# Spreading the first pair's output, residual sum and router logits over five scan steps, and reordering the turn of the pairs

### What is the reference?

```python
# attention-like part: a selective scan (state space model) over 4 sequences of 256 steps, 256 channels, 16 states
x_dbl = einsum(x_proj_w, u);  dt_lo, Bm, Cm = split(x_dbl)           # u: gated convolution of the context
delta = softplus(dt_proj_w @ dt_lo + dt_proj_b);  A = -exp(A_log)
state = state * exp(delta_t * A) + (delta_t * u_t) * B_t              # for every t, 16 states a channel
y_t = sum over states of state * C_t
y = (y + D * u) * silu(z)                                             # z = layernorm(x)
x = x + swapaxes(y)                                                   # x1 below
# mixture of experts, 8 experts, top 2 of 1024 tokens
h = layernorm(x);  logits = 30 * tanh(h @ w_gate / 30);  probs = softmax(logits)
mask = top 2 of probs
out = x + sum over e of (silu(h @ w1[e]) * (h @ w3[e])) @ w2[e] * (probs * mask)[:, e]
```

### Which lines change?

The first pair's y is turned, copied and added to x, and its router logits are computed in two parts, within steps 10 to 14 of the scans; the results pass through banks 6 and 7, and ScalarE copies them out before the next rows of C are written there. GpSimd makes the first pair's x1 and sum of logits. The second pair's logits are split into a part of x, ahead of the last sums, and a part of y, and they go to bank 3. GpSimd finishes the second pair's delta one step earlier for each half. At the turn, rows of B and C are sent ahead of sums that stood before them, and the gate of the first pair's y and the opening of banks 0 and 1 move from step 8 to step 9. The order of ScalarE's table loads behind the scans is changed. In the diff, new tiles and semaphores are left out (`x_logits` and `raw_logits` are 128 x 4 x 8; `zn` is reused for the copy of y).

```diff
             load_expert(E - 3)
-            sp.wait_ge(s_state, PAIRS * N2 * ET)
-            sp.wait_ge(s_prod, PAIRS * N2 * ET)
-            sp.wait_ge(s_gz, PAIRS)
...
                 sp.dma_start(opened_rows[:, g * TT:(g + 1) * TT], xs[:, g * TT:(g + 1) * TT]).then_inc(s_acci[g], 16)
+                if g == 0:
+                    sp.wait_ge(s_state, PAIRS * N2 * ET)
+                    sp.wait_ge(s_prod, PAIRS * N2 * ET)
+                    sp.wait_ge(s_gz, PAIRS)
...
+            def sum_logits_of_first_pair():
+                pool.wait_ge(s_lgc, 2)
+                pool.tensor_tensor(raw_logits[:], raw_logits[:], x_logits[:], ALU.add).then_inc(s_raw, 1)
+            def add_x1_of_first_pair():
+                pool.wait_ge(s_xtt, 1)
+                pool.wait_ge(s_zn, TT)
+                pool.wait_ge(s_ytc, 1)
+                for b in range(2):
+                    pool.tensor_tensor(xs[:, 2 * b:2 * b + 2], xs[:, 2 * b:2 * b + 2], zn[:, 2 * b:2 * b + 2], ALU.add).then_inc(s_x1, 1)
...
                             pool.tensor_tensor(prod[:, et], states[par][et], c_rows[:, par], ALU.mult).then_inc(s_prod, 1)
+                            if n2 == N2 + 5 and et == 0:
+                                add_x1_of_first_pair()
...
                                 max_plus_ln(et)
+                            finish_delta(0)
                         if n2 == 6:
-                            finish_delta(0)
+                            finish_delta(1)
                         if n2 == 7:
-                            finish_delta(1)
                             gate_z(0)
-                        if n2 == N2 + 5:
+                        if n2 == N2 + 6:
+                            sum_logits_of_first_pair()
+                        if n2 == N2 + 3:
...
                                 softplus_max(1, et)
-                        if n2 in (N2 + 5, N2 + 7):
-                            x_columns((n2 - N2 - 5) // 2)
-                        if n2 in (1, 2, N2 + 5, N2 + 7):
+                        if n2 in (N2 + 3, N2 + 7):
+                            x_columns((n2 - N2 - 3) // 4)
+                        if n2 == N2 + 4:
+                            act.wait_ge(s_lgx, 1)
+                            act.activation(x_logits[:].rearrange("p t e -> p (t e)"), ps[:, 6, 0:TT * E], ACT.Copy).then_inc(s_lgc, 1)
+                        if n2 == N2 + 5:
+                            act.wait_ge(s_yt, 2)
+                            act.wait_ge(s_gz, PAIRS)
+                            act.activation(zn.rearrange("p t l -> p (t l)"), ps[:, 6:8].rearrange("p b c -> p (b c)"),
+                                           ACT.Copy).then_inc(s_ytc, 1)
+                        if n2 == N2 + 6:
+                            act.wait_ge(s_lg, 1)
+                            act.activation(raw_logits[:].rearrange("p t e -> p (t e)"), ps[:, 6, 0:TT * E], ACT.Copy).then_inc(s_lgc, 1)
+                        if n2 in (1, 2) or n2 >= N2 + 3:
...
                             split_bc()
-                        if n2 in (5, N2 + 2):
+                        if n2 in (5, N2 + 1):
                             z_norm(p)
-                        if n2 in (6, N2 + 3):
+                        if n2 in (6, N2 + 2):
...
             second_root(0)
+            load_table(ACT.Tanh, 1)
...
             second_root(1)
+            act.wait_ge(s_seed, 2)
...
-                pe.wait_ge(s_yg, ET * (p + 1))
-                for t in range(TT):
-                    b, half = t // 2, t % 2
-                    for et in range(ET):
-                        mm = pe.transpose(ps[:, (2, 4)[p] + b, half * DI + et * P:half * DI + (et + 1) * P],
+                for et in range(ET):
+                    pe.wait_ge(s_yg, ET * p + et + 1)
+                    for t in range(TT):
+                        b, half = t // 2, t % 2
+                        mm = pe.transpose(ps[:, (6, 4)[p] + b, half * DI + et * P:half * DI + (et + 1) * P],
                                           yg[:, p * ET + et, b, half * P:(half + 1) * P], ident[:])
-                    if half:
-                        mm.then_inc(s_yt, 1)
+                        if et == ET - 1 and half:
+                            mm.then_inc(s_yt, 1)
...
-                def logits(g, bank):
+                def logits_of_x(g, bank, alone):
+                    for t in range(g * TT, (g + 1) * TT):
+                        for k in range(HK):
+                            mm = pe.matmul(ps[:, bank, t * E:(t + 1) * E], x_t[k][:, t * P:(t + 1) * P], wgc[:, k],
+                                           start=(t == g * TT and k == 0), stop=(alone and k == HK - 1), skip_group_check=True)
+                    if alone:
+                        mm.then_inc(s_lgx, 1)
+                def logits_of_y(g, bank, alone):
...
                         b, half = t % TT // 2, t % 2
-                        for k in range(HK):
-                            pe.matmul(ps[:, bank, t * E:(t + 1) * E], x_t[k][:, t * P:(t + 1) * P], wgc[:, k],
-                                      start=(k == 0), stop=False)
...
                             mm = pe.matmul(ps[:, bank, t * E:(t + 1) * E], yg[:, g * ET + et, b, half * P:(half + 1) * P],
-                                           wgc[:, et], start=False, stop=(et == ET - 1))
+                                           wgc[:, et], start=(alone and t == g * TT and et == 0), stop=(et == ET - 1),
+                                           skip_group_check=True)
...
                         if last and par and p == PAIRS - 1:
-                            pe.wait_ge(s_crow, n2 + 1)
-                            pe.wait_ge(s_xtc, HK * TG)
-                            logits(0, 7)
...
                             pe.wait_ge(s_state, ET * n2 + 1)
-                            turn_y(0)
+                            pe.wait_ge(s_xtc, HK * TG)
+                            logits_of_x(1, 3, False)
...
                                 dt_proj(1)
-                            elif n2 in (N2 + 4, N2 + 6):
-                                turn_x((n2 - N2 - 4) // 2)
+                            elif n2 in (N2 + 2, N2 + 6):
+                                turn_x((n2 - N2 - 2) // 4)
+                            elif n2 == N2 + 3:
+                                pe.wait_ge(s_xtc, HK)
+                                logits_of_x(0, 6, True)
+                            elif n2 == N2 + 4:
+                                turn_y(0)
+                            elif n2 == N2 + 5:
+                                logits_of_y(0, 6, True)
...
                                 broadcast_c(*following)
-                            if n2:
+                            if n2 == N2 - 1:
+                                sum_products(n2 - 1, 0)
+                            elif n2 == N2 + 1:
+                                pe.wait_ge(s_yg, ET)
+                                add_skip(1, True)
+                                sum_products(n2 - 1, 0)
+                            elif n2:
...
                             broadcast_b(*following, 1)
+                            if n2 in (N2 - 1, N2 + 1):
+                                sum_products(n2 - 1, 1)
...
                                 broadcast_c(*following)
-                            if n2 in (N2 + 4, N2 + 6):
-                                pe.wait_ge(s_xtc, HK * (n2 - N2 - 2) // 2)
+                            if n2 in (N2 + 2, N2 + 6):
+                                pe.wait_ge(s_xtc, HK * ((n2 - N2 + 2) // 4))
                                 broadcast_c(*following)
-                            if n2 == N2:
-                                pe.wait_ge(s_yg, ET)
-                                add_skip(1, True)
-                            sum_products(n2, 0)
+                            if n2 == N2 + 3:
+                                pe.wait_ge(s_lgc, 1)
+                                broadcast_c(*following)
+                            if n2 == N2 + 4:
+                                pe.wait_ge(s_ytc, 1)
+                                broadcast_c(*following)
+                            if n2 == N2 + 5:
+                                pe.wait_ge(s_lgc, 2)
+                                broadcast_c(*following)
+                            if n2 not in (N2 - 2, N2):
+                                sum_products(n2, 0)
...
+            pe.wait_ge(s_state, PAIRS * N2 * ET)
             turn_y(1)
-            logits(1, 6)
+            logits_of_y(1, 3, False)
...
-            def gate_y(p):
+            def gate_y(p, et):
                 dve.wait_ge(s_gz, p + 1)
-                for et in range(ET):
-                    dve.wait_ge(s_sum, (p + 1) * N2 * ET)
-                    dve.scalar_tensor_tensor(yg[:, p * ET + et], ps[:, et].rearrange("p (b l) -> p b l", b=2), 0.5,
-                                             gz[:, p, :, et], ALU.mult, ALU.mult).then_inc(s_yg, 1)
+                dve.wait_ge(s_sum, (p + 1) * N2 * ET - (ET - 1 - et))
```

(57 more changed lines are left out.)

### What does the profiler show before the change?

One profiled execution on the slowest core, in us unless ns is written; L12 is line 12 of the kernel. 1 busy time (PEld: TensorE's weight loads), 2 busy tenths in 40 slices (PEclk: granted clock), 3 DMA queues, 4 the chain that ended last, 5 costly groups with the idle time before them and its releaser, 6 DMA issues.

```text
span 327.0 us, 3180 instructions
## 1 busy us (share of the span) xinstructions
PE 273.6 (84%) x933; PEld 144.7 (44%) x933; DVE 191.9 (59%) x300; ACT 137.4 (42%) x226; POOL 170.8 (52%) x142
## 2 busy tenths in 40 slices
PE   6999598777859977799711999999999999999981
PEld 2433142322323323365710456656565665656641
DVE  1559899999959999995878333324233242322410
ACT  1369487999343875551720022131221313213130
POOL 8249548789995876882003204435333563543331
PEclk9989799999796999997655699999999999999997
DMA  7200997000023000001395102322352423242222
GB/s 225 97 0 0 327 376 264 0 0 0 0 84 109 2 0 0 0 3 65 89 338 182 48 1 34 56 41 39 60 160 34 64 41 58 33 61 36 27 24 31
DMA packets 18160, 24.59 MB, mean 75 GB/s; under 512 B 2152, under 2 KB 13168, under 8 KB 18128
## 3 DMA queue, kind: packets, MB, share of 16 engines
q1 hardware_dynamic: 12128, 17.03, 15.6%
q0 software_dynamic: 4416, 6.03, 11.6%
q10 hardware_dynamic: 1600, 1.33, 1.2%
HBM read 19.02 MB, written 6.42 MB: 78 GB/s over the span
## 4 chain that ended last, share of the span: by engine, by line
PE 53%; DVE 15%; POOL 10%; issue 9%; ACT 6%; DMA 5%; POOLq 1%; ACTq 0%; DVEq 0%
PE ps L998 24%; PE ps L1018 11%; POOL prod L495 4%; DVE w_all L1170 4%; ACT w_all L667 4%; DMA out<-c_rows,index 3%; PE ps L884 3%; PE ps L799 3%; PE ps L1010 3%; DVE ps L1159 3%; DMA channel<-in_channel_rows 2%; PE ps L807 2%; PE ps L903 2%; PE ps L986 1%; DVE ctx_pad L1170 1%
## 5 line engine op out<-in xcount | busy, mean ns | idle before, releaser
L998 PE MATMUL ps<-w_all,c_rows 128*128 (+1 forms) x184 | 89.1, 609 | 0.9 <-DVE c_rows L1339 0.8
L884 PE MATMUL ps<-prod,ident 128*128 128x512 f32 x128 | 63.2, 618 | 2.0 <-POOL prod L495 2.0
L1339 DVE COPY c_rows<-ps 128x256 f32<-128x256 f32 x23 | 9.8, 425 | 90.1 <-PE ps L986 90.1
L754 ACT ACTIVATE prod<-ps 128x512 f32<-128x512 f32 x23 | 13.7, 597 | 110.6 <-PE ps L998 110.6
L667 ACT ACTIVATE w_all<-delta,neg_a 128x510 f32<-128x510 f32 x64 | 42.4, 711 | 27.5 <-DVE w_all L1170 10.3
L540 POOL DMA_INDIRECT out<-c_rows,index x15 | 23.7, 1579 | 45.4 <-ACT c_rows L768 30.1
L998 PEld LDWEIGHTS ps<-w_all,c_rows 128*128 128x128 f32 x184 | 34.0, 196 | 26.6 <-issue 25.5
L1018 PE MATMUL ps<-w_all,c_rows 128*128 (+1 forms) x184 | 43.6, 380 | 0.8 <-ACT c_rows L760 0.8
L495 POOL TENSOR_TENSOR prod<-w_all,c_rows 128x1024 f32<-128x1024 f32 x16 | 37.6, 2360 | 8.4 <-DVE w_all L1170 8.4
L1159 DVE TENSOR_TENSOR ps<-du,ps 128x1024 f32<-128x1024 f32 x32 | 38.7, 1210 | 4.1 <-POOL du L460 3.6
L518 POOL DMA_INDIRECT xg<-normed_rows,index x23 | 23.1, 1003 | 30.1 <-DVE index L1291 23.4
(11 more groups left out here) (214 smaller groups left out, 332.2 us busy)
## 6 DMA issues: line engine op xcount, KB each, us to landing
w_all<-in_w SPq DMA_DIRECT2D x24, 512.0 KB, 7.2
xs<-in_x ACTq DMA_DIRECT2D x2, 512.0 KB, 7.7
sum_rows<-xs SPq DMA_DIRECT2D x2, 512.0 KB, 5.5
normed_rows<-u SPq DMA_DIRECT2D x2, 512.0 KB, 4.2
u<-in_conv_w_t SPq DMA_DIRECT2D x1, 512.0 KB, 5.4
xg<-normed_rows,index POOLq DMA_INDIRECT x23, 2.8
ctx_pad<-in_ctx_t ACTq DMA_DIRECT2D x1, 256.0 KB, 3.5
ctx_pad<-in_ctx_t SPq DMA_DIRECT2D x1, 256.0 KB, 6.0
```

Of the source, the lines that this page charges most:

```text
L754: act.activation(g_tanh[:, s % 2], ps[:, s % 2], ACT.Tanh, scale=0.5).then_inc(s_gt, 1)
L884: mm = pe.matmul(ps[:, et], ident[:], prod[:, et, j], start=False, stop=final and j == 1, skip_group_check=True)
L998: mm = pe.matmul(ps[:, bank + s % 2], xgt[:, s % 2, k * P:(k + 1) * P], weights_of(e, at + k * I, I), start=(k == 0), stop=(k == HK - 1))
```

### How long did it take before?

| what | value |
|---|---|
| time, median of 3 runs | 329.01 us (328.21 to 329.23) |
| the profiled execution's own time | 328.82 us |
| its span | 327.0 us |
| PE busy | 273.6 us (84%) |
| DVE busy | 191.9 us (59%) |
| POOL busy | 170.8 us (52%) |
| ACT busy | 137.4 us (42%) |

### What happened to the run time?

New time over old: 0.9742, so faster.

The changed kernel takes 320.21 us (median; 319.58 to 320.84) against 328.78 us: a ratio of 0.9742, 95% interval 0.9708 to 0.9777, about 8.5 us less. The spans of the two profiled executions, 327.0 and 318.6 us, differ by 8.4 us.

| stretch | before | after | difference |
|---|---|---|---|
| start to the end of step 6's second scan | 80.79 us | 79.74 us | -1.05 |
| from there to the end of the last scan | 67.17 us | 64.11 us | -3.06 |
| from there to the start of the second pair's choice (MAX8) | 16.94 us | 11.78 us | -5.16 |
| from there to the end | 162.10 us | 162.97 us | +0.87 |

The account below looks back on a forecast made before the run. VectorE was taken to set the pace between the turn and the last scans. Turn 3.2 plus last scan to router's choice 4.8, less 0.3 for late B rows, gives 7.7 us: 321.3 us, range 318.8 to 325.5.

Parts of the forecast that it names:

- The turn: Turn of the state pairs: most of VectorE's 3.63 us idle time waiting for GpSimd's du goes, about 3.2 us.
- The last prod's wait: Behind the last scan: the prod no longer waits for a sum standing behind pair 0's logits on TensorE, 2.2 us.
- The last sums and the gate: After the last prod: they follow without pair 0's turn, add and statistics on VectorE, some 1.3 us.
- The second logits: Before the choice: VectorE's 1.83 us wait goes, half their matmuls running before the last sums; tanh table load costs 0.5 us.
- Late rows of B in the scan steps: Scan steps: VectorE waits for late B rows from TensorE, 0.3 us taken off the gain.
- The strongest case against the forecast: Scan steps: full TensorE sends B rows late in five steps, VectorE idles about 2 us each, about 331.5 us; slower 0.06.
- The forecast's own sum: Scan steps: TensorE's spare 6.6 us must hold about 5.2 us of new work (logits 3.5, turn 1.7).
- Moves forward unchanged: After the router's choice: everything that follows only starts earlier and is otherwise unchanged; no gain or loss counted.

### Why was the prediction right, and where it was not?

The main cause of the 8.5 us: TensorE, GpSimd and VectorE no longer stop for each other at two places. At the turn of the pairs VectorE's wait of 3.63 us for du (GpSimd's product of delta and u) is gone, worth 3.06 us in the traces; putting the whole turn back cost 3.0 us. From the last scan to the second pair's choice (VectorE's MAX8) the path is 5.16 us shorter (16.94 to 11.78 us), because the first pair's logits, turn and add no longer stand between the last scan and the last sums, and its statistics run on VectorE while the last prod (GpSimd's product of the last states with C) is made. That the place of the logits matters was shown by an experiment; how the 5.16 us divide between place and TensorE's clock is worked out from the traces below.

- **The turn, forecast 3.2 us, measured 3.06.** The forecast had delta made a step sooner and the sums of the products sent behind the rows of B. The mechanism held, with one thing unseen: the two halves depend on each other. With delta alone made late again the kernel lost 5.6 us, with TensorE's order alone put back 2.9 us. Early delta makes step 6's prods late, and sums that wait for them hold up rows of B that stand behind them; rows ahead of sums make the sums late, and prods that wait for them hold up a delta that stands behind them. In the profiles of both runs the late sums were made longer by a granted clock of 0.50 (3.62 and 3.78 us instead of 1.98), which by estimate is up to 1.8 us of each loss; the whole change took the same slow sum (3.62 us) without a wait.
- **The last prod's wait, forecast 2.2 us, measured 2.13** (it started 2.20 us after the last scan, now 0.07). The forecast put it all down to the first pair's logits, which stood on TensorE ahead of a sum that the prod needs. That such work at that place delays the prod was shown by putting 16 matmuls of 512 columns there, 3.6 us: the prod then started 2.18 us after the last scan, and the choice came 2.77 us later. That both numbers are near 2.2 is partly luck. In that run TensorE came to the place 0.9 us later than before the change, behind a stretch at the lower clock. And the clock had a part before the change, which was not forecast: the sum ahead of the last prod took 2.78 us; such a sum takes 1.88 us at full clock. So by estimate about 0.9 of the 2.20 us was the clock and 1.3 the logits' place. From 148.3 to 151 us, after 3.5 us of matmuls with 8 columns and the first microsecond of that sum, TensorE had the lower clock (0.50 in the column behind the busy times):

```profile
148.30:151.00 2.70, 2.70 (x9) 1.56 (x8) 0.05 (x1) 0.00 (x0) 0.84 (x1) 0.50 0.00 0
```

- **The last sums and the gate, forecast 1.3 us, measured 1.63**: from the start of the last prod to the end of the last gate 6.81 us before, 5.18 after. The forecast gave as the reason that the first pair's turn, add and statistics no longer stand there; the traces agree, but no run put them back by themselves.
- **The second logits, forecast 1.8 - 0.5 = 1.3 us, measured 1.40**, from the last gate to the choice (7.93 to 6.53 us): VectorE's wait of 1.83 us for these logits went, and ahead of the choice it now waits 0.58 us for ScalarE's tanh, which stands behind its table load, where it waited 0.23 before. The number came out by luck, for the reason given for the 1.8, that half of the matmuls run before the last sums, is the step that failed: with all of them moved behind the sums again the time stayed the same and VectorE did not wait. Before the change these logits took 6.4 us, at a granted clock of 0.50 for most of that time (row below); in the run that moved them all behind the sums they took 3.6 us at 1.00. From their start before the change, at 157.94 us, 3.6 us would have ended at 161.5, ahead of the 162.58 at which VectorE was ready; by this estimate the old wait was the lower clock's. Why the clock held here and not there no run settles.

```profile
160.00:164.40 4.40, 4.30 (x21) 4.21 (x20) 2.14 (x13) 1.69 (x3) 0.00 (x0) 0.50 0.90 243
```

- **Late rows of B in the scan steps, forecast -0.3 us, measured nothing**: TensorE rose to 37.08 of 38 us, yet VectorE's scans kept their 3.45 us from step 10 to the end. The strongest case against the forecast rested on this and did not come. The forecast's own sum was wrong here: it set 5.2 us of new work against 6.6 us of spare time, but 3.5 of the 5.2 us, the first pair's logits, already stood in that stretch before the change (143.72 to 147.21 us). And the 37.08 us hold about 1.7 us of lower clock: one sum and the rows of B and C behind it took 4.36 us, mostly at 0.50, and 2.67 us at 1.00 in the run that only moved the second pair's logits.
- **"Moves forward unchanged", said of all that follows the choice, is not refuted**: in the two profiles 0.87 us were lost there (162.10 to 162.97 us), 0.43 of it in the first expert's matmuls, 6.73 instead of 6.30 us, at the lower clock for much of that time. But the six other kernels with the change, none of which alters anything behind the choice, took 160.9 to 161.8 us for it and 5.1 to 6.1 us for those matmuls, so the 0.87 us belong to this one profile.
- **An early 1.05 us was not the change's.** It lies ahead of the first altered instruction: the projection of the second pair in step 0 took 3.44 us in the profile before and 1.94 after, and anything from 1.94 to 3.31 us in the other runs, none of which touched it. By it the two profiles flatter the change by 1.05 us, and by the last point they wrong it by 0.87; that the two nearly cancel is luck.

The time was 1.1 us under the forecast of 321.3 us. The terms of the changed stretches add up to 3.06 + 5.16 = 8.22 us against the 7.7 forecast; the missing 0.3 us of late rows and 0.3 more in the last sums and the gate are most of the difference. The terms are those of one profile of each kernel, and the clock, which has a part in two of them, varies: beside the experiments, 19 executions of the kernel before on one chip took 325.9 us at a mean clock of 0.940 to 330.7 us at 0.916.

### What carries over to other kernels?

Where several in-order engines hand work round in a ring, moving one engine's instruction forward only moves the wait, until what it pushes back is also taken off the head of the next engine's queue: each half of this reordering alone gained next to nothing or lost 2.7 us against the old order (some of it through a lower clock), and both together gained 3 us. A filled stage can take more work if the engine that paces it is another one and its inputs have slack: TensorE's busy time rose by 5.7 us, about 1.7 of it lower clock, under 38 us of VectorE without a wait. And when matmuls are moved, their price at the old place is read with the granted clock beside it: some 3.5 us of matmuls cost 2.8 us where the clock held, and 8.6 us, with narrower matmuls, where it fell. The clock has to be compared ahead of the place as well, and over more than one profile.

### What did the runs show of the hardware that was not expected?

TensorE's granted clock fell to the lower of its two levels (1.2 of 2.4 GHz) with no gap in its records: in the run with the second copy of pair 0's logits (32 matmul records of 8 columns, with a weight load each) at 142.2 us, 2.4 us after the first of them; in the run with 16 matmuls of 512 columns at the same place it stayed at 1.00 from 140 to 148 us. TensorE was recorded busy 8.00 of 8.00 us in both. The lower clock (0.50 in the mean of 142.4 to 156 us) made the sum behind the logits take 3.76 us instead of 1.88.

That narrow matmuls bring the clock down is not shown by this. In the scan steps of the changed kernel 16 matmuls of 8 columns, from 127.1 us on, were followed by 0.50 from 129.6 to 133.0 us; in the run with the second copy and in the run that moved the second pair's logits, the same 16 matmuls stood at the same place, from 127.3 us on, and the clock stayed at 1.00 from 124 to 138 us. So the same instructions were followed by either level, and what decides it stays open.

The Trainium skill, page "TensorE: Matmul & The Clock Gate", section "Why this matters for your kernels", advises to avoid idle gaps between bursts of matmuls so that the clock does not drop. In the run with the second copy there was no gap in the records while the logits ran, and the clock dropped all the same; the measurement decides here, and the granted clock has to be read from the trace and not from the busy share.
